# Moving the router matmuls ahead of the layer-norm chain and the routing arithmetic behind the K and V projections

### What is the reference?

```python
xn = _layernorm(x)
# attention branch
q, k, v = split(xn @ w_qkv.T + b_qkv)          # 16 heads of 64
q = silu(q); k = softmax(k, over tokens)
out = q @ (k.T @ v)                            # per head
out = _layernorm(out) * sigmoid((xn @ w_g1.T + b_g1) @ w_g2.T + b_g2)
attn = out @ w_out.T + b_out
# expert branch
logits = xn @ Wr.T                             # 8 experts
top_vals, top_idx = top_k(logits, 2)
w = softmax(top_vals)
pos = position of the token in its expert's list, in token order
keep = pos < 769                               # capacity
ffn = sum over the two experts of w * keep * (xn @ We[e])
return x + attn + ffn
```

### What does the change do?

The logit matmuls move from beside the normalisation to a place ahead of the mean and deviation rows, together with the small subtraction that makes `wr_lo`. The column transposes of `r` and of the mean move from PSUM bank 2 to bank 4. The eviction of the logits moves ahead of the normalisation, and the normalisation runs by blocks of 512 tokens on the outside and feature chunks on the inside. The K projection is put before the sigmoid and the counting of positions, with a wait for each block of `xn`; the V projection is put before the rest of the counting, with the offset matmul as its ninth item. The KV product waits for the end of the counting.

```diff
@@ -267,6 +267,24 @@
                     dve("tensor_copy", qrow[:, 512 * tb:512 * (tb + 1)],
                         bank(4 + tb)[0:1, :], inc=(tb == TB - 1))
                 t_stats_ev = c["dv"]
+                w("vector", "d1", t_consts1)
+                w("vector", "d2", t_wrhi)
+                t_wrlo = dve("tensor_tensor",
+                             wr_lo[:].rearrange("p c e -> p (c e)"),
+                             wr_sb[:].rearrange("p c e -> p (c e)"),
+                             wr_hi[:].rearrange("p c e -> p (c e)"), ALU.subtract)
+                w("tensor", "dv", t_wrlo)
+                w("tensor", "d2", t_wrhi)
+                for h in range(HC):
+                    for tb in range(TB):
+                        sl = slice(512 * tb, 512 * (tb + 1))
+                        mm(bank(tb)[0:8, :], wr_hi[:, h, :], xhi[:, h, sl],
+                           start=(h == 0), stop=False)
+                        mm(bank(tb)[0:8, :], wr_lo[:, h, :], xhi[:, h, sl],
+                           start=False, stop=False)
+                        mm(bank(tb)[0:8, :], wr_hi[:, h, :], xlo3[:, h, sl],
+                           start=False, stop=(h == HC - 1), inc=(tb == TB - 1))
+                t_rt_pe = c["pe"]
                 dve("tensor_scalar_mul", crow[:], srow[:], 1.0 / D, inc=False)
                 t_mu1 = dve("tensor_scalar_mul", drow[:], qrow[:], 1.0 / D)
                 w("scalar", "dv", t_mu1)
@@ -281,26 +299,18 @@
                 t_r_bf = dve("tensor_copy", drow[:], srow[:])
                 w("tensor", "dv", t_r_bf)
                 for tc in range(NT):
-                    mm(bank(2)[:, tc:tc + 1], drow[0:1, 128 * tc:128 * (tc + 1)],
+                    mm(bank(4)[:, tc:tc + 1], drow[0:1, 128 * tc:128 * (tc + 1)],
                        ones_b[0:1, 0:1], start=True, stop=True)
...
                 dve("tensor_mul", qrow[:], crow[:], drow[:], inc=False)
                 w("vector", "pe", t_cols_pe)
                 t_rows = dve("tensor_scalar_mul", crow[:], qrow[:], -1.0)
-                w("vector", "pe", t_cols_pe)
-                dve("tensor_copy", r_c[:], bank(2)[:, 0:NT], inc=False)
...
                                 -1.0, None, op0=ALU.mult)
-
-                w("vector", "d1", t_consts1)
-                w("vector", "d2", t_wrhi)
-                t_wrlo = dve("tensor_tensor",
-                             wr_lo[:].rearrange("p c e -> p (c e)"),
-                             wr_sb[:].rearrange("p c e -> p (c e)"),
-                             wr_hi[:].rearrange("p c e -> p (c e)"), ALU.subtract)
 
                 t_reps_toks = []
                 for which, rowsrc in ((0, drow), (1, crow)):
@@ -318,36 +328,6 @@
                                                reps[:, which, 512 * tb:512 * (tb + 1)],
                                                bank(7)[:, :]))
                 t_reps = c["dv"]
-                t_xn_h = []
-                t_rt_h = []
-                for h in range(HC):
-                    if h == 0:
-                        w("vector", "dv", t_reps)
-                    for tb in range(TB):
-                        sl = slice(512 * tb, 512 * (tb + 1))
-                        dve("tensor_tensor", tmpb[:, :], xhi[:, h, sl],
-                            reps[:, 0, sl], ALU.mult, inc=False)
-                        dve("tensor_tensor", xn[:, h, sl], tmpb[:, :],
-                            reps[:, 1, sl], ALU.add, inc=(tb == TB - 1))
-                    t_xn_h.append(c["dv"])
-                    if h == 0:
-                        w("tensor", "dv", t_wrlo)
-                        w("tensor", "dv", t_xlo)
-                        w("tensor", "dv", t_cols_ev)
-                    for tb in range(TB):
-                        sl = slice(512 * tb, 512 * (tb + 1))
-                        mm(bank(tb)[0:8, :], wr_hi[:, h, :], xhi[:, h, sl],
-                           start=(h == 0), stop=False)
-                        mm(bank(tb)[0:8, :], wr_lo[:, h, :], xhi[:, h, sl],
-                           start=False, stop=False)
-                        mm(bank(tb)[0:8, :], wr_hi[:, h, :], xlo3[:, h, sl],
-                           start=False, stop=(h == HC - 1), inc=(tb == TB - 1))
-                    t_rt_h.append(c["pe"])
-                t_xn = c["dv"]
-                t_rt_pe = c["pe"]
-                w("gpsimd", "dv", t_xn)
-                t_kvz = gps("memset", scr_b[:, :], 0.0)
-
                 lgt_f = fpool[0:8, :]
                 lgt_hi = bpool1[0:8, 0, :]
                 lgt_lo = bpool1[0:8, 1, :]
@@ -359,8 +339,23 @@
                 dve("tensor_copy", lgt_hi[:, :], lgt_f[:, :], inc=False)
                 t_lgt_hl = dve("tensor_tensor", lgt_lo[:, :], lgt_f[:, :], lgt_hi[:, :],
                                ALU.subtract)
+                t_xn_tb = []
+                w("vector", "dv", t_reps)
+                for tb in range(TB):
+                    sl = slice(512 * tb, 512 * (tb + 1))
+                    for h in range(HC):
+                        dve("tensor_tensor", tmpb[:, :], xhi[:, h, sl],
+                            reps[:, 0, sl], ALU.mult, inc=False)
+                        dve("tensor_tensor", xn[:, h, sl], tmpb[:, :],
+                            reps[:, 1, sl], ALU.add, inc=(h == HC - 1))
+                    t_xn_tb.append(c["dv"])
+                t_xn = c["dv"]
+                w("gpsimd", "dv", t_xn)
+                t_kvz = gps("memset", scr_b[:, :], 0.0)
...
+
                 w("tensor", "dv", t_lgt_hl)
                 w("tensor", "d2", t_ltri)
+                w("tensor", "dv", t_cols_ev)
...
@@ -406,14 +401,42 @@
                     nv1c[:].rearrange("p (n o) -> p n o", o=1).broadcast_to([128, NT, E]),
                     ALU.is_equal, inc=False)
                 t_d = dve("tensor_tensor", dsc[:], v0c[:], nv1c[:], ALU.add)
+                w("gpsimd", "dv", t_r_bf)
+                t_offz = gps("memset", offr[0:1, 0:E], 0.0)
+                t_H = dve("tensor_tensor", hbf[:], oh0[:], oh1[:], ALU.add)
+
+                tok_k = {}
+                tok_v = {}
+                for tc in range(NT):
+                    for ob in range(2):
+                        idx = tc * 2 + ob
+                        bnk = idx % 4
+                        if idx == 0:
+                            w("tensor", "dv", t_lgt_ev)
+                            w("tensor", "d2", t_wk)
+                        w("tensor", "dv", t_xn_tb[tc // 4])
+                        if idx >= 4:
+                            w("tensor", "ac", tok_k[idx - 4])
+                        for h in range(HC):
+                            mm(bank(bnk), xn[:, h, 128 * tc:128 * (tc + 1)],
+                               wkv[:, 0, h, 512 * ob:512 * (ob + 1)],
+                               start=(h == 0), stop=False)
+                        mm(bank(bnk), ones_b[0:1, 0:128],
+                           bk_sb[:, 512 * ob:512 * (ob + 1)], start=False,
+                           stop=True, inc=True)
+                        tk = c["pe"]
+                        w("scalar", "pe", tk)
+                        tok_k[idx] = act("activation",
+                                         expK[:, tc, 512 * ob:512 * (ob + 1)],
+                                         bank(bnk), AF.Exp)
+                t_k_pe = c["pe"]
+                t_k_ac = c["ac"]
+
                 w("scalar", "dv", t_d)
                 t_w0 = act("activation", w0c[:], dsc[:], AF.Sigmoid)
                 w("vector", "ac", t_w0)
                 dve("tensor_scalar", w1c[:], w0c[:], 1.0, -1.0, op0=ALU.subtract,
                     op1=ALU.mult, inc=False)
-                w("gpsimd", "dv", t_r_bf)
-                t_offz = gps("memset", offr[0:1, 0:E], 0.0)
-                t_H = dve("tensor_tensor", hbf[:], oh0[:], oh1[:], ALU.add)
                 w("tensor", "dv", t_H)
                 mm(bank(5)[:, 0:128], ltri_sb[:], hbf[:], start=True, stop=True)
                 mm(bank(6)[0:1, 0:128], ones_c_b[:, 0:1], hbf[:], start=True, stop=True,
...
@@ -428,10 +451,37 @@
                         offr[0:1, 8 * (tc - 1):8 * tc], totr[0:1, 8 * (tc - 1):8 * tc],
                         ALU.add, inc=(tc == NT - 1))
                 t_off = c["dv"]
-                w("tensor", "dv", t_off)
-                mm(bank(6)[:, 0:128], ones_f[0:1, 0:128], offr[0:1, :], start=True,
-                   stop=True, inc=True)
-                t_offrep_pe = c["pe"]
+
+                t_offrep_pe = None
+                for tc in range(NT):
+                    for ob in range(2):
+                        idx = tc * 2 + ob
+                        bnk = idx % 4
+                        if idx == 0:
+                            w("tensor", "d2", t_wv)
+                        if idx == 8:
+                            w("tensor", "dv", t_off)
+                            mm(bank(6)[:, 0:128], ones_f[0:1, 0:128], offr[0:1, :],
+                               start=True, stop=True, inc=True)
+                            t_offrep_pe = c["pe"]
```

(43 more changed lines are left out.)

### Where does the old version spend its time?

The page is one execution under the profiler, slowest core; times in us unless marked ns, Lnnn a source line. Parts: engine busy times, 40 slices in busy tenths (PEclk is TensorE's granted clock), DMA queues, the critical chain, the costliest instruction groups (busy, mean ns, idle before and its releaser), DMA issues.

```text
span 1129.7 us, 11155 instructions; the slowest of 8 cores (1120.5 to 1129.7 us)
## 1 busy us (share of the span) xinstructions
PE 879.6 (78%) x3914; PEld 357.3 (32%) x3914; DVE 452.6 (40%) x692; ACT 103.6 (9%) x123; POOL 57.8 (5%) x58
## 2 busy tenths in 40 slices
PE   2330624999988997604548999999999999999993
PEld 0000211333344332200003334444444444444441
DVE  1238674002321006275883334444444444444441
ACT  1221001220001220511220000000000000000000
POOL 1011000000000000000000000000000000000244
PEclk8565775999997997755558999999999999999997
DMA  6844501004021004000000021213130404040266
GB/s 137 199 113 74 85 1 37 1 1 75 1 42 34 1 1 75 0 0 0 1 0 1 1 41 35 44 32 52 24 61 15 67 9 75 1 75 1 83 233 242
DMA packets 23300, 55.59 MB, mean 49 GB/s; under 512 B 4752, under 2 KB 4752, under 8 KB 22224
## 3 DMA queue, kind: packets, MB, share of 16 engines
q0 software_dynamic: 16160, 29.68, 16.4%
q1 hardware_dynamic: 4208, 12.63, 3.8%
q10 hardware_dynamic: 2880, 12.58, 3.1%
HBM read 76.18 MB, written 8.39 MB: 75 GB/s over the span
## 4 chain that ended last, share of the span: by engine, by line
PE 64%; DVE 17%; DMA 11%; issue 4%; ACT 2%; DVEq 1%; POOL 0%; POOLq 0%; ACTq 0%
PE PS L167 64%; DMA ar<-x_fm 6%; DMA y<-fpool 5%; DVE scr_b L177 5%; DVE ar L177 5%; DVE srow L177 3%; DVE reps L177 1%; ACT bpool L184 1%; DVE qrow L177 1%; ACT qrow L184 1%; DVEq L176 1%; DVE crow L177 0%; DVE drow L177 0%; DVE bpool L177 0%; DVE lcor L177 0%
## 5 line engine op out<-in xcount | busy, mean ns | idle before, releaser
L167 PE MATMUL PS<-ar 128*128 128x512 bf16 (+1 forms) x3200 | 703.1, 377 | 17.1 <-DVE ar L177 9.5
L167 PEld LDWEIGHTS PS<-ar 128*128 128x128 bf16 x3200 | 302.3, 99 | 382.3 <-issue 52.5
L177 DVE SCALAR_TENSOR_TENSOR ar<-PS,lc,ar 128x512 bf16<-128x512 f32 x256 | 192.1, 750 | 251.1 <-PE PS L167 251.1
L177 DVE CAST ar<-PS 128x512 bf16<-128x512 f32 x96 | 66.4, 692 | 168.2 <-PE PS L167 165.0
L167 PE MATMUL PS<-ar,ones_c_b 128*1 128x512 bf16 x64 | 24.0, 515 | 58.3 <-ACT bpool L184 57.9
L184 ACT ACTIVATE ar<-PS 128x512 bf16<-128x512 f32 x64 | 38.2, 597 | 94.5 <-PE PS L167 94.5
L177 DVE TENSOR_TENSOR ar<-fpool,ar 128x2048 bf16<-128x2048 f32 x8 | 18.3, 2292 | 58.8 <-DMA ar<-x_fm 30.2
L198 POOL DMA_DIRECT2D ar<-we x8 | 7.0, 873 | 664.1 <-PE PS L167 664.1
L167 PE MATMUL PS<-bpool,wg_sb 64*128 64x512 bf16 x32 | 18.7, 585 | 28.3 <-DVE ar L177 28.3
L167 PE MATMUL PS<-drow,ones_b 1*128 1x512 bf16 x8 | 4.6, 581 | 44.2 <-DVE crow L177 35.2
L191 POOL TENSOR_TENSOR fpool<-ar,fpool 128x1024 f32<-128x1024 bf16 x16 | 34.2, 2136 | 91.2 <-DVE ar L177 59.7
(11 more groups left out here) (109 smaller groups left out, 266.5 us busy)
## 6 DMA issues: line engine op xcount, KB each, us to landing
ar<-we POOLq DMA_DIRECT2D x8, 2048.0 KB, 16.2
fpool<-x_tm SPq DMA_DIRECT2D x16, 512.0 KB, 4.1
y<-fpool ACTq DMA_DIRECT2D x16, 512.0 KB, 4.0
ar<-x_fm POOLq DMA_DIRECT2D x8, 512.0 KB, 7.6
fpool<-x_fm ACTq DMA_DIRECT2D x4, 1024.0 KB, 6.8
fpool<-x_fm SPq DMA_DIRECT2D x4, 1024.0 KB, 9.2
ar<-wk_t POOLq DMA_DIRECT2D x1, 2048.0 KB, 17.0
ar<-wv_t POOLq DMA_DIRECT2D x1, 2048.0 KB, 15.5
```

The source lines that it names most:

```text
L167: i = eng.matmul(out, l, r, start=start, stop=stop)
L177: getattr(eng, name)(*a, **k).then_inc(S["dv"], 1)
```

### How fast was the old version?

| what | value |
|---|---|
| time, median of 2 runs | 1129.44 us (1128.81 to 1130.07) |
| the profiled execution's own time | 1131.32 us |
| its span on the slowest core | 1129.7 us |
| spans of the 8 cores | 1120.5 to 1129.7 us |
| TensorE matmul busy | 879.6 us (78%) |
| VectorE busy | 452.6 us (40%) |
| ScalarE busy | 103.6 us (9%) |
| share of the chain that ended last: TensorE, VectorE, DMA | 64%, 17%, 11% |

### What happened to the run time?

Faster: a run takes 0.86% less time than it did.

The changed kernel takes 1120.29 us in the median, the kernel before 1129.98 us in the runs beside it. The ratio is 0.9914, with a 95% interval of 0.9902 to 0.9926: 9.7 us less (8.4 to 11.1), and the prediction said 1117 us, 12 us less.

What follows compares the result with a forecast made beforehand. No engine is full between the first layer-norm statistics and the K projection; TensorE waits for a serial VectorE chain. 19 - 4.2 - 0.5 - 2 = 12 us gained, so 1117 us, between 1110 and 1124.

Steps and rivals of the forecast that it cites:

- The gain of 19 us at K's start: Start of the K projection: its first matmuls come at about 169 us instead of 188.08, a gain of 19 us.
- K would not use its per-block waits: Ahead of K: logit copies for the product queued before it stand behind all activation work on VectorE, so K starts about 169.
- the moved router matmuls would be free: Under the statistics chain: 96 matmuls take about 22 us, from near 87.5 to near 110, and cost nothing.
- The case against it: Moved router matmuls at half clock throughout: about 41 us, column transposes held until 128, some 17 us late; about 1134 us.
- What was given back: Losses at V and the KV product set against K's gain: 4.2, 0.5 and about 2 us, 6.7 us together.
- The wait of the KV product for the counting: Behind V: the count chain follows V's last eviction and the KV product waits for its end, 4.2 us lost.
- The offset matmul inside V: In the V projection: the added offset matmul costs 0.5 us.
- The lower clock in the KV product: Start of the KV product: first 64 matmuls, 2.74 us before, may run at half clock after the wait; about 2 us.

### Why was the prediction right?

**The main cause.** The gain comes from starting the K projection before the routing arithmetic (the sigmoid, the counting, the offsets) instead of after it: K's first matmul came 18.4 us earlier, and 6 to 7 us of that were lost again behind V, where the KV product now waited for the counting. With that reordering alone the kernel took 1121.57 us, 0.9934 of the kernel before, against 0.9914 for the whole change. With the other half alone, the router matmuls and logit copies moved ahead, it took 1129.47 us, which is 0.9997 and no measurable gain. The intervals of the reordering alone and of the whole change overlap, so the 2.2 us between them show nothing more.

**The gain of 19 us at K's start.** It measured 18.4 us on the slowest core, from the last square of the statistics to K's first matmul (113.19 to 94.77 us), and as much by the median of the eight cores. The reordering alone brought 17.0 us of it, the moved router matmuls and logit copies alone 1.2 us. The forecast had the normalisation end near 168.5 us and K start at about 169; the copies and the product between the two took 1.4 us (169.39 to 170.81) and not 0.5.

**That K would not use its per-block waits.** This was right, and is shown. In the changed kernel TensorE sat idle for 33.33 us ahead of a small product (the router weights' sums, spread over 128 partitions) that lies in front of K in program order. Its inputs are copied by VectorE, and those copies stood behind the 64 normalisation instructions. With the copies and the product put ahead of the normalisation and nothing else moved, K started 71.08 us after the last square of the statistics instead of 94.77, did not wait for VectorE again, and the kernel took 1096.61 us. The change as made left 23.7 us there, more than twice what it gained.

**That the moved router matmuls would be free.** They ran from 88.57 to 111.49 us, at a mean granted clock of 0.91, under a chain whose cast ended at 112.12 us. The prediction said about 22 us, and it was 22.92. The case against it, that they would run at half clock throughout and hold the column transposes back by 17 us, did not come about: they began at three in 1.28 us, and from 92.77 us on they ran three in 0.65 us; the transposes waited for the cast and not for them.

**What was given back.** Three terms were forecast. The wait of the KV product for the counting was set at 4.2 us; KV started 5.17 us after the last eviction of V began, and 0.84 us after it in the kernel before, so 4.3 us. The offset matmul inside V, which spreads the routing offsets over the partitions, was set at 0.5 us; the next matmul came 0.41 us after the bias matmul ahead of it instead of the usual 0.32, so 0.1 us. The lower clock in the KV product was estimated at 2 us, by doubling the 2.74 us of its first 64 matmuls, which would make 2.7 and not 2; those 64 took 4.41 us, 1.7 more on the slowest core, and the whole KV product took 25.5 instead of 23.4 us by the median of the eight cores, 2.1 us (2.5 by the mean). The slowest core also took 4.15 instead of 2.87 us from Q's first matmul to ScalarE's table load, but over the eight cores nothing of that is left: the medians there are 3.74 and 3.75 us. With the counting put inside V, TensorE idled 1.15 us ahead of KV, the stretch from KV's start to that table load went from 29.4 back to 26.3 us, where it was 26.8 in the kernel before, and the kernel took 1113.81 us. The Trainium skill says, in TensorE: Matmul & The Clock Gate, Part 1, that the throttled clock is the default and that activity releases it. The trace agrees where the matmuls are dense: the moved router matmuls went from three in 1.28 to three in 0.65 us. The KV product, after 5.34 us of idling, stayed at a granted clock of 0.50 (the 1.2 GHz level) for all of its 25.46 us, with TensorE busy for 17.86 of them.

**The sum.** Forecast were 12 us; 9.7 were measured (8.4 to 11.1). The mechanism was right and the terms that were off are small, in both directions: 0.6 us less at K's start, 0.4 less for the offset matmul. The trace of the slowest core gives 18.4 at K's start, plus 0.5 because K and V together ran 140.08 instead of 140.53 us, less 4.3 and 3.1 (the 1.3 at Q's start included): 11.4 us up to Q's first result. In the traced execution the last input chunk came 1.15 us later than in that of the kernel before, which no part of the change touches, and the spans differ by 9.8 us, so half a microsecond lies behind that result. Counted from the last square, the eight cores' median went from 1052.8 to 1042.9 us, 9.9 us less. Behind Q's first result it went from 772.7 to 773.9 us, where the cores of either kernel lie 3 to 5 us apart: part of the gap between 12 and 9.7 us may lie there, and why is not shown. One execution of each kernel was traced.

### What carries over to other kernels?

Where engines keep program order, a finer wait on an operand brought nothing here, because a small instruction ahead of it in the same queue waited for the whole: look at what the last instruction before the stage waited for (here 33.33 us for a copy of eight numbers) and move that first. Work that is taken off one chain should be put where its engine has slack in the middle of a long stage and not at the stage's end: the same twelve instructions cost some 6 us more behind V than inside it (6.5 by the medians, 5.7 by the ratios). When a wait is put ahead of a stage of small matmuls, look at the granted clock behind it too: here the wait cost 4.3 us, and the KV product at the lower clock some 2 us on top. And read such a term over all cores: on the slowest core alone it looked like 3.1 us.

### What did the runs show of the hardware that was not expected?

Keeping TensorE at work just ahead of the broadcasts sped up the first of the eight and no other. In the changed kernel the first broadcast matmul follows the router matmuls and takes 0.37 us; the next, after 3.89 us of idling, takes 0.58 us, as all eight did in the kernel before. The timeline, slowest core:

```profile
113.06 0.37 PE L167 MATMUL PS<-drow,ones_b 1*128 1x512 bf16 x1
...
117.32 0.58 PE L167 MATMUL PS<-drow,ones_b 1*128 1x512 bf16 x1 [3.89 <-DVE reps L177]
...
118.91 0.58 PE L167 MATMUL PS<-drow,ones_b 1*128 1x512 bf16 x1 [1.01 <-DVE reps L177]
```

And the overlap of K with the normalisation was free on both sides: with the product moved ahead, VectorE's 64 normalisation instructions took from about 135.4 to 169.24 us, 0.53 us each, and K's groups of eight matmuls took 1.90 us each after the first two (3.57 and 2.12), the same as in the kernels where they ran apart.
